# A ring of three score banks, values in one block per key tile, and output transposes in a maxima bank

## What was changed

Scores go round three banks instead of two. The turned negatives and the tasks take one turn each in the same ring, a task before the scores of key tile 4 and the negatives before those of key tile 6; ACT reads them at the same places. The value matmuls of a key tile, before two groups of 4 x 256 columns at two places, become one group of 4 x 512 columns between the second and the third score of the next tile. The output transposes go to one half of a maxima pair and take one turn in the order of the maxima. In the last unit the scores no longer use halves of the pairs.

```diff
+    TASK_AT, NEG_AT, OUTPUT_AFTER = 4, 6, 5
+    score_banks = (banks[0], banks[1], banks[3])
+    ring = []
+    for u in range(UNITS):
+        for kt in range(KT):
+            if kt == TASK_AT and u in MIDDLE:
+                ring.append(("task", u))
+            if kt == NEG_AT and u + 1 < UNITS:
+                ring.append(("negated", u + 1))
+            ring += [("score", EXPS * u + HG * kt + h) for h in range(HG)]
...
+    def turn_of_output(u):
+        if u >= UNITS - 2:
+            return MAXES * UNITS + u
+        return turn_of_maximum(MAXES * (u + 2) + EARLY + OUTPUT_AFTER) + 1
...
-    def score_bank(u, h):
-        if u == UNITS - 1 and h >= 2:
-            return pair_banks[h - 2][:, 1, :]
-        return banks[h % 2][:, :]
...
-            def values(u, kt, half):
+            def values(u, kt):
                 pe.wait_ge(s_exp, u * EXPS + HG * (kt + 1))
                 tile = (u // (UNITS // 2)) * KT + kt
-                cols = slice(HALF_CH * half, HALF_CH * (half + 1))
                 for h in range(HG):
-                    mm = nc.tensor.matmul(banks[2][32 * h:32 * h + 32, cols], v_op[:, tile, :],
-                                          probs[:, 2 * (kt % 2) + h // 2, h % 2, cols],
-                                          start=(kt == 0 and half == 0), stop=(kt == KT - 1 and half == 1))
-                if half:
-                    mm.then_inc(s_pv, 1)
+                    mm = nc.tensor.matmul(banks[2][32 * h:32 * h + 32, :], v_op[:, tile, :],
+                                          probs[:, 2 * (kt % 2) + h // 2, h % 2, :], start=(kt == 0), stop=(kt == KT - 1))
+                mm.then_inc(s_pv, 1)
...
             def outputs(u):
+                turn = turn_of_output(u)
                 pe.wait_ge(s_pvcopy, u + 1)
-                pe.wait_ge(s_ncopied, min(u + 2, UNITS))
-                if u == UNITS - 1:
-                    pe.wait_ge(s_ratio, u)
+                pe.wait_ge(s_red, turn - 1)
                 for t in range(TPC):
-                    mm = nc.tensor.transpose(banks[3][:, P * t:P * (t + 1)], pv_sb[:, P * t:P * (t + 1)], ident[:])
-                mm.then_inc(s_ot, 1)
+                    mm = nc.tensor.transpose(pair_banks[turn % 2][:, 1, P * t:P * (t + 1)], pv_sb[:, P * t:P * (t + 1)], ident[:])
+                mm.then_inc(s_mx, 1)
...
-                if last:
-                    pe.wait_ge(s_red, UNITS * MAXES)
...
+                    if kt == TASK_AT and u in MIDDLE:
+                        perform(u)
+                    if kt == NEG_AT and not last:
+                        wait_for_bank("negated", u + 1)
+                        negated(u + 1, ring_bank("negated", u + 1))
                     scores(u, kt, 0)
                     part_of_maximum(kt, 0)
                     scores(u, kt, 1)
                     part_of_maximum(kt, 1)
-                    part_of_values(kt, 0)
+                    last_values(kt)
                     scores(u, kt, 2)
                     part_of_maximum(kt, 2)
                     scores(u, kt, 3)
                     part_of_maximum(kt, 3)
-                    part_of_values(kt, 1)
-                    if kt == 1 and u:
+                    if 2 * kt + 1 == OUTPUT_AFTER and u:
                         outputs(u - 1)
```

More of the change, by code:

```diff
@@ L40 @@
 ROWS, SLOTS = P // HEAD_TILES, HG // HEAD_TILES
-HALF_CH = CH // 2
 STACK = 96
@@ L314, in first_attention @@
     s_sc, s_exp, s_pv, s_pvcopy = sem("s_sc"), sem("s_exp"), sem("s_pv"), sem("s_pvcopy")
-    s_ot, s_recip, s_ratio, s_added = sem("s_ot"), sem("s_recip"), sem("s_ratio"), sem("s_added")
-    neg_bank = banks[3][:, :].bitcast(BF16)
+    s_recip, s_added = sem("s_recip"), sem("s_added")
     MAXES = TPC * HG
@@ L331, in first_attention, with ring_bank, turn_of_maximum @@
     COPY_UNIT = {1: 1, 4: 2, 8: 3}
+    TASK_AT, NEG_AT, OUTPUT_AFTER = 4, 6, 5
[8 more added lines that the diff above has]
+            ring += [("score", EXPS * u + HG * kt + h) for h in range(HG)]
+    turn_of = {entry: e for e, entry in enumerate(ring)}
+    def ring_bank(kind, n):
+        return score_banks[turn_of[kind, n] % len(score_banks)]
+    def turn_of_maximum(n):
+        u, k = divmod(n - MAXES - EARLY, MAXES)
+        return n + max(0, u - 1) + (1 if u >= 1 and k > OUTPUT_AFTER else 0)
+    def turn_of_output(u):
+        if u >= UNITS - 2:
+            return MAXES * UNITS + u
+        return turn_of_maximum(MAXES * (u + 2) + EARLY + OUTPUT_AFTER) + 1
     def item(n):
@@ L385, in maximum @@
                     pe.wait_ge(s_k, CHUNKS if u >= UNITS // 2 else 2)
-                    if n >= 2:
-                        pe.wait_ge(s_red, n - 1)
+                    if turn_of_maximum(n) >= 2:
+                        pe.wait_ge(s_red, turn_of_maximum(n) - 1)
                 first_key = (u // (UNITS // 2)) * SEQ + half * CH
-                mm = nc.tensor.matmul(pair_banks[n % 2][:, half, :], query_rows(u, h, MROW)[:, P * t:P * (t + 1)],
+                mm = nc.tensor.matmul(pair_banks[turn_of_maximum(n) % 2][:, half, :], query_rows(u, h, MROW)[:, P * t:P * (t + 1)],
                                       k_op[row_tile(h, MROW), first_key:first_key + CH], start=True, stop=True)
@@ L392, in maximum, with wait_for_bank @@
                     mm.then_inc(s_mx, 1)
-            def scores(u, kt, h):
[L396 to L401, removed]
+            def wait_for_bank(kind, n):
+                turn = turn_of[kind, n] - len(score_banks)
+                if turn < 0:
+                    return
+                reader, m = ring[turn]
+                if reader == "score":
+                    pe.wait_ge(s_exp, m + 1)
+                elif reader == "negated":
+                    pe.wait_ge(s_ncopied, m + 1)
+                else:
+                    consumed(MIDDLE[m])
+            def scores(u, kt, h):
+                n = EXPS * u + HG * kt + h
+                wait_for_bank("score", n)
                 key = (u // (UNITS // 2)) * SEQ + P * kt
-                nc.tensor.matmul(score_bank(u, h), k_op[row_tile(h, KROWS), key:key + P], query_rows(u, h, KROWS),
+                nc.tensor.matmul(ring_bank("score", n)[:, :], k_op[row_tile(h, KROWS), key:key + P], query_rows(u, h, KROWS),
                                  start=True, stop=True).then_inc(s_sc, 1)
-            def values(u, kt, half):
+            def values(u, kt):
                 pe.wait_ge(s_exp, u * EXPS + HG * (kt + 1))
                 tile = (u // (UNITS // 2)) * KT + kt
-                cols = slice(HALF_CH * half, HALF_CH * (half + 1))
                 for h in range(HG):
-                    mm = nc.tensor.matmul(banks[2][32 * h:32 * h + 32, cols], v_op[:, tile, :],
-                                          probs[:, 2 * (kt % 2) + h // 2, h % 2, cols],
-                                          start=(kt == 0 and half == 0), stop=(kt == KT - 1 and half == 1))
-                if half:
-                    mm.then_inc(s_pv, 1)
+                    mm = nc.tensor.matmul(banks[2][32 * h:32 * h + 32, :], v_op[:, tile, :],
+                                          probs[:, 2 * (kt % 2) + h // 2, h % 2, :], start=(kt == 0), stop=(kt == KT - 1))
+                mm.then_inc(s_pv, 1)
             def consumed(task):
@@ L427, in consumed, with perform, negated @@
                     pe.wait_ge(s_v, n + 1)
-            def perform(task):
-                name, n = task
+            def perform(u):
+                name, n = MIDDLE[u]
+                bank = ring_bank("task", u)
+                wait_for_bank("task", u)
                 if name == "query":
-                    project_q(n, banks[3])
+                    project_q(n, bank)
                 elif name == "turn":
-                    norm.tensor(pe, n, [banks[3], banks[3]])
+                    norm.tensor(pe, n, [bank, bank])
                 elif name == "key":
-                    project_k(n, banks[3])
+                    project_k(n, bank)
                 else:
-                    project_v(n, banks[3])
-            def negated(u):
+                    project_v(n, bank)
+            def negated(u, bank):
                 pe.wait_ge(s_nparts, u + 1)
                 for t in range(TPC):
-                    mm = nc.tensor.transpose(neg_bank[0:MARKS * HG, P * t:P * (t + 1)],
+                    mm = nc.tensor.transpose(bank[:, :].bitcast(BF16)[0:MARKS * HG, P * t:P * (t + 1)],
                                              neg_parts[:, t, :, :, :].rearrange("p r n s -> p (r n s)"), ident16[:])
@@ L467, in part_of_maximum, with last_values @@
                         maximum(n, half)
-                def part_of_values(kt, half):
+                def last_values(kt):
                     if kt:
-                        if kt == 1 and u and half == 0:
+                        if kt == 1 and u:
                             pe.wait_ge(s_pvcopy, u)
-                        values(u, kt - 1, half)
+                        values(u, kt - 1)
                     elif u:
```

(60 more changed lines are left out.)

## What the kernel has to compute

```python
q = (x @ Wq.T).reshape(B, S, NH, DK).transpose(0, 2, 1, 3)
k = x @ Wk.T
v = x @ Wv.T
dist = jnp.einsum('bhqd,bkd->bhqk', q, k) * scale
dist = jax.nn.softmax(dist, axis=-1)
att = jnp.einsum('bhqk,bkd->bhqd', dist, v)
```

## Baseline

| | us |
|---|---|
| median of three runs | 998.01 |
| the profiled execution | 997.43 |
| its span | 995.6 |
| PE busy, DVE busy, ACT busy in the span | 920.0, 655.3, 587.4 |
| DVE busy in 275 to 300 us, a stretch of the first attention | 21.98 of 25 |
| ACT busy in the same stretch | 20.24 of 25 |
| PE busy in the same stretch | 23.24 of 25 |

### Its profile

How to read it: one execution, slowest core, us unless ns; L and a number is a source line. 1 busy time by engine, 2 the same in 40 slices (tenths; PEclk the granted TensorE clock), 3 DMA queues, 4 the chain that set the end, 5 groups by cost and what they waited for, 6 DMA issues and landing times. The chain is left out here.

```text
span 995.6 us, 17695 instructions
## 1 busy us (share of the span) xinstructions
PE 920.0 (92%) x6172; PEld 422.6 (42%) x6172; DVE 655.3 (66%) x1134; ACT 587.4 (59%) x1018; POOL 81.0 (8%) x143
## 2 busy tenths in 40 slices
PE   5799999999999999899999858998998999899997
PEld 2122322322322222588888732333332633233486
DVE  6999889889998893475555633564554375455543
ACT  3078888778888888522222434775664366576631
POOL 1000000000000004012131010000000000000000
PEclk8589999999999999799999958998998999999999
DMA  1202011001000000200000094222432213200001
GB/s 56 36 7 31 4 23 18 1 2 23 18 3 22 14 1 2 72 16 17 25 23 16 1 113 51 34 39 30 63 40 35 35 24 46 32 1 0 0 2 42
DMA packets 30795, 25.34 MB, mean 25 GB/s; under 512 B 3664, under 2 KB 30480, under 8 KB 30736
## 3 DMA queue, kind: packets, MB, share of 16 engines
q1 hardware_dynamic: 30232, 24.08, 15.2%
q10 hardware_dynamic: 504, 0.46, 0.4%
HBM read 7.03 MB, written 1.05 MB: 8 GB/s over the span
## 5 line engine op out<-in xcount | busy, mean ns | idle before, releaser
L694 DVE TENSOR_REDUCE tops<-pair 128x1 f32<-128x1024 f32 x256 | 304.8, 1220 | 34.2 <-PE pair L389 28.0
L580 ACT ACTIVATE probs<-bank 128x512 f32<-128x512 f32 x496 | 268.6, 594 | 67.3 <-PE bank L403 63.4
L1326 ACT ACTIVATE probs<-pair 128x1024 f32<-128x1024 f32 x192 | 151.3, 812 | 104.3 <-PE pair L1206 103.9
L403 PE MATMUL bank<-q_op,k_op 59*128 59x512 bf16 x464 | 160.7, 386 | 12.6 <-DMA q_op<-neg_t 7.3
L389 PE MATMUL pair<-k_op,q_op 56*128 56x512 bf16 x480 | 167.4, 395 | 3.5 <-DMA q_op<-q_parts 1.4
L1222 PE MATMUL bank<-probs,v_sb 128*64 128x512 f32 (+3 forms) x768 | 169.1, 521 | 0.0
L412 PE MATMUL bank<-probs,v_op 128*32 128x256 f32 x2048 | 164.9, 394 | 2.2 <-ACT probs L580 0.4
L1418 DVE TENSOR_SCALAR probs<-probs 128x1024 f32<-128x1024 f32 (+3 forms) x160 | 86.5, 540 | 38.0 <-ACT probs L1326 36.5
L1206 PE MATMUL pair<-arena 96*128 (+4 forms) x384 | 98.6, 340 | 6.1 <-DMA arena<-parts 5.5
L899 PE MATMUL pair<-x_parts,w_parts 128*128 128x512 f32 x384 | 98.8, 406 | 2.9 <-PEq L352 1.6
L403 PEld LDWEIGHTS bank<-q_op,k_op 59*128 59x128 bf16 x464 | 39.9, 93 | 143.1 <-ACT probs L580 113.1
(11 more groups left out here) (147 smaller groups left out, 771.8 us busy)
## 6 DMA issues: line engine op xcount, KB each, us to landing
arena<-parts SPq DMA_DIRECT2D x96, 128.0 KB, 4.4
q_op<-q_parts SPq DMA_DIRECT2D x49, 64.0 KB
x<-x_in SPq DMA_DIRECT2D x4, 256.0 KB, 3.5
w_up<-gate_w SPq DMA_DIRECT2D x8, 128.0 KB, 2.1
w_up<-up_w SPq DMA_DIRECT2D x8, 128.0 KB, 2.2
w_down<-down_w SPq DMA_DIRECT2D x8, 128.0 KB, 2.3
out<-x SPq DMA_DIRECT2D x4, 256.0 KB, 2.3
w_down<-wqk SPq DMA_DIRECT2D x12, 64.0 KB, 4.3
```

The source lines that it names most:

```text
L403: nc.tensor.matmul(score_bank(u, h), k_op[row_tile(h, KROWS), key:key + P], query_rows(u, h, KROWS), start=True, stop=True).then_inc(s_sc, 1)
L580: nc.scalar.activation(probs[:, 2 * (kt % 2) + h // 2, h % 2, :], score_bank(u, h), ACT.Exp, scale=SCALE0 / COPIES0).then_inc(s_exp, 1)
L694: nc.vector.tensor_reduce(tops[:, u, t, h:h + 1], pair_banks[n % 2][:, :, :], axis=AX.XY, op=ALU.max).then_inc(s_red, 1)
L1326: nc.scalar.activation(probs[:, i % 4, :, q0:CH], pair_banks[i % 2][:, :, q0:CH], ACT.Square, bias=1.0, scale=0.25).then_inc(s_square, 1)
```

## A guess before measuring

The first attention was taken as a near tie of DVE's reductions and ACT's exponentials. A unit summed to 21.4 us against 21.7, fourteen units giving 4 us, so 994 us, between 979 and 1007.

## On the chip

Slower: a run takes 0.79% more time than it did.

The changed kernel takes 1006.21 us (median of four runs, 1004.26 to 1007.67) against 998.06 before (median of four, 997.97 to 998.77): 1.0079 times as long, 95% interval 1.0061 to 1.0097. That is slower by 8 us, where 994 us was forecast.

What follows compares the result with a forecast made beforehand.

Steps and rivals of the forecast that it cites:

- The circle: First attention, per key tile: values, next tile's third and fourth score and exponentials form a serial loop of 2.5 us.
- the sum for a unit: First attention: eight loops 20.2, result 0.6, outputs 0.3, negatives and tasks 0.3, together 21.4 us against 21.7.
- The length of the block: PE's value matmuls: 4 x 512 columns at full pace take 1.0 us, as four 256-column products do at slow pace.
- the output term: Output transposes in the first attention: they lose some 0.3 us a unit.
- the prediction's own terms: Per unit: about 0.85 us saved on bank and DMA waits, outputs lose 0.3, each loop 0.05 to 0.1 longer.
- The wait of the scores for the DMA of the negatives: Seam of two units, where ACT idles 1.16 us: removed, as the negatives are copied four exponentials (2.2 us) earlier.
- The result copy: Copy of a unit's result: 0.6 us, now lying in the loop in full.
- the negatives: Negatives of the maxima, counted with the tasks: 0.3 us a unit.
- The last unit: Last unit of the first attention, bound by ACT: loses its 1.1 us wait and little else.
- The way to the other side: Loop of 2.65 us a tile: unit 22.5 us, kernel about 1008 us; chance of slower by over 0.2% 0.33.
- transposes pushing the values back: One of two reasons offered for a 2.65 us loop; the other was one more semaphore delay.
- The other bound: DVE alone sets the pace, 16 reductions and 0.8 us of output work: unit 20 us, kernel 974 us.

## Looking back

### Why the prediction was wrong

**The main cause.** The values of a key tile as one block of 4 x 512 columns between the second and third score make PE and ACT wait for each other in a circle: the block, the third score behind it, the third and fourth exponential, the next block. It takes 2.56 us a tile, where a tile took 2.45 us before. With that block put back as two halves, and all else as changed, the kernel took 970.3 us instead of 1006.2, and a unit 19.33 us instead of 22.29. With the block alone in the kernel before it took 1025.1 us against 1000.1. With the same block moved behind the fourth score it took 988.0 us, so most of the loss does not come from the block's length alone: it comes from the length at this place.

**The circle was foreseen, its size nearly so.** The prediction put it at 2.5 us: block 1.0, score to exponential 0.42, two exponentials 1.1. The trace after has 1.00, 0.42, 1.08 and 0.06 for the hand-over, 2.56. In the sum for a unit eight circles stood at 20.2 us and came out at 20.48, 0.3 us more. The length of the block had been taken from matmuls at the slow pace, half as wide, and that held: 1.00 us. The Trainium skill (TensorE: Matmul & The Clock Gate, "The mechanism") says that matmuls start and end strictly in program order; the trace agrees: the third score's PSUM bank comes free with the same exponential that the block waits for, and the score starts 1.00 us after the block in front of it. By the Trainium skill (FP8 and Floating Point Precision, "TensorE Precision Notes") a true FP32 product takes four passes; the block takes 1.00 us beside 0.22 from one bf16 score to the next (278.29 to 278.51 in the trace after), which fits four passes of four products side by side and just as well four products one after another, and no run here tells them apart.

**The step that failed is the output term.** The prediction gave the output transposes 0.3 us a unit, without a working; they add 1.00. It left out that a turn in the order of the maxima makes the next maximum wait for one more reduction (PE idles 0.48 us for DVE), with a score and the value block behind it. With the outputs in the score ring instead, the kernel took 996.3 us and a unit 21.67: the transposes then add 0.32 us to their tile and 0.08 to the next, near the 0.3 forecast, so the turn costs 0.62 us a unit, 8.7 us in 14 units. It costs so much only beside the undivided block: with the values in halves and the turn kept, DVE ran without a gap and the kernel took 970.3 us. The 0.7 us missing in the sum are most of the 0.9 by which the unit came out longer than forecast (22.29 against 21.4). Without them it would have been 21.6 us, a small gain on the 21.7 before; with them it is 0.5 to 0.6 us longer than before. Even the small gain was less certain than the sum of 21.4 us made it look: taken as differences to the 21.7 us before, the prediction's own terms (0.85 us saved, 0.3 lost to the outputs, 0.05 to 0.1 lost in each of eight circles) give 21.6 to 22.0 us.

**What held, and what did not.** The wait of the scores for the DMA of the negatives is gone: ACT had a gap of 1.16 us before the first exponential of a unit and now has none there. The result copy adds 0.49 us (0.6 forecast) and the negatives 0.32 (0.3 with the tasks). Units 1 to 7, which have tasks, lost only 0.2 to 0.5 us each. The last unit was forecast to gain by the loss of a wait of 1.1 us. That wait is gone too, but the stretch of 21.39 us that held it takes 22.29, and the one behind it, to the last result copy, 20.13 instead of 19.56.

**The way to the other side** was priced at 22.5 us a unit and 1008 us, and the kernel arrived at 22.29 and 1006.2, inside the stated range of 979 to 1007 but near its upper end, slower where faster was forecast. That way was put down to a circle of 2.65 us or to transposes pushing the values back; the second is what happened, through the turn. **The other bound**, DVE alone at 20 us a unit and 974 us, was right as a limit, and a little high: with the halves back, DVE ran without a gap at 19.33 us and 970.3.

**Not settled.** 2.4 us of the profiled difference lie behind the first attention, in stages whose instructions are the same. Across six traces these stages took 588.2 to 593.6 us, the longer the lower the mean granted clock (0.954 to 0.943); why the clock differs is not shown. With the values in halves the rest of the change gains 30 us on the kernel before; no run separates in this the third score bank, the earlier turn of the negatives and the new place of the outputs.

### What to carry to other kernels

When two engines feed each other, follow one item round the circle, through every instruction that stands between its steps in program order, and sum the durations: here 2.56 us, although DVE needs 2.3 to 2.4 us for the two reductions of a tile, ACT 2.1 for its four exponentials, and PE 2.2 even with the values in halves. Large blocks belong where the engine that waits for them still has work in hand; moving this one by two scores was worth 18 us, cutting it in two 36. Such a circle can hide what the rest of a change gains: with the values in halves the changed kernel took 970.3 us, with the undivided block 1006.2, slower than before the change. A guest in a ring of two buffers makes the next owner wait for one more consumer step, here 0.62 us a unit.

### What the runs showed of the hardware

- Value matmuls of 4 x 512 fp32 columns hold PE for 1.00 us (start to next start), of 4 x 256 for 0.58 (268.61 to 269.19 with the halves back; in the kernel before as well, 285.77 to 286.35). Two halves cost PE about 0.16 us more than the block, and the kernel with them was still the fastest of the six.
- PE's busy share told nothing of this: 93% in the span at 968.6 us, 90% at 1004.4, 88% at 1025.2. By the Trainium skill (Perfetto Trace Analysis, "Identifying the Most-Contended Engine") the busy share of matmuls is no good measure of how close a kernel is to roofline, because pipelined instructions look smaller in the trace. Here the shown length and the pace part the other way: a score is shown 0.39 us long where the next starts 0.22 us later.
- DVE's reductions of 1024 columns are shown at 1.22 us each, but eleven in a row took 12.88 us, 1.17 each, and a pair 2.36. The next starts before the last one's shown end.
